# Two-layer attention and mixture-of-experts kernel: the down product moved to the end of the slot, and the upper parts of the turned tokens written by ScalarE

### What is the reference?

```python
# layer 1, attention on xn = layernorm(x)
comb = einsum('bhnd,md->bhnm', dn, proj) - norm_sq
comb = comb - max(comb, axis=-1, keepdims=True)
features = exp(comb) / sqrt(m) + EPS            # of the queries and of the keys
...
# layer 1, experts, for each of C = 2 cycles
gate = xf @ router_W[j] + router_b[j]           # top 2 of 6, softmax over them
h = einsum('nh,ehi->eni', xf, exp_Wup) + exp_bup[:, None, :]
h = silu(einsum('eni,eij->enj', h, exp_Wg) + exp_bg[:, None, :]) * h
eo = einsum('eni,eih->enh', h, exp_Wdown) + exp_bdown[:, None, :]
combined = einsum('ne,enh->nh', weights, eo)
s = (xf @ share_Wup + share_bup).reshape(-1, NS, I)
s = silu(s @ share_Wg + share_bg) * s
share_out = (s @ share_Wdown + share_bdown).sum(axis=1)
y = residual + combined + share_out
y = y * rsqrt(mean(y * y) + EPS) * norm_w[j]
```

### Which lines change?

On PE, the down product of expert k-2 moves from between the gate and the up product to the end of slot k, behind the attention's products of that slot; the biases' product goes with it. Only the down product of expert 7, for which `gather` waits, stays where it was. ScalarE reads the turned tokens twice from `ps_m`: it writes `x_hi` and then `curt`. GpSimd no longer makes `x_hi`, only `x_lo`, and waits for both.

```diff
             def halve(r):
 
+                pool.wait_ge(hi_ready, r.b + 1 + BASE)
+                carry_wait(core, pool)
                 pool.wait_ge(read[TURN], r.b + 1 + BASE)
                 carry_wait(core, pool)
-                pool.tensor_copy(x_hi[:, r.side, r.cyc], curt[:, r.side, r.cyc]).then_inc(hi_ready, 1)
-                pool.wait_ge(hi_ready, r.b + 1 + BASE)
                 pool.tensor_tensor(x_lo[:, r.side, r.cyc], curt[:, r.side, r.cyc], x_hi[:, r.side, r.cyc].bitcast(F32),
                                    ALU.subtract).then_inc(lo_ready, 1)
...
             def turn(r):
-                move(r, TURN, curt[:, r.side, r.cyc], ps_m[:, :])
+                act.wait_ge(made[TURN], r.b + 1 + BASE)
+                act.activation(x_hi[:, r.side, r.cyc], ps_m[:, :], ACT.Copy).then_inc(hi_ready, 1)
+                act.activation(curt[:, r.side, r.cyc], ps_m[:, :], ACT.Copy).then_inc(read[TURN], 1)
...
                 if run:
                     gate(run, k)
                 r, x = behind(k, 2, prev, run)
-                if r:
+                if r and x == STEPS - 1:
                     down_step(r, x)
-                    if x == NS - 1:
-                        biases(r)
                 if run:
                     up(run, k)
                 if k == 0 and prev:
...
                     comb(run, {0: 0, 1: 1, 2: 2, 4: 3}[k])
                 if run and k in (3, 6):
                     turn_q(run, k // 6, nxt if k == 6 else None)
+                if r and x < STEPS - 1:
+                    down_step(r, x)
+                    if x == NS - 1:
+                        biases(r)
```

### What did one profiled run look like?

One profiled execution on the slowest core, in us unless ns is written; L12 is line 12 of the kernel. 1 busy time (PEld: TensorE's weight loads), 2 busy tenths in 40 slices (PEclk: granted clock), 3 DMA queues, 4 the chain that ended last, 5 costly groups with the idle time before them and its releaser, 6 DMA issues.

```text
span 2146.3 us, 45648 instructions
## 1 busy us (share of the span) xinstructions
PE 1808.2 (84%) x12976; PEld 1339.5 (62%) x12976; DVE 1765.1 (82%) x3794; ACT 1139.4 (53%) x1822; POOL 589.3 (27%) x835
## 2 busy tenths in 40 slices
PE   7122999999999995976998999989989889899997
PEld 6111555655555653764776777767767667677775
DVE  6675888888888882436998999999999989989997
ACT  3000455555555553423665666656656666566575
POOL 3002344444444443013131221230312211302210
PEclk9999999999999997997999999999999999999999
DMA  6001333333333321642332332323333323332322
GB/s 237 30 0 50 108 104 103 105 109 104 97 103 105 105 82 40 181 124 67 93 94 77 99 93 75 100 75 93 92 89 95 90 79 92 87 89 82 102 80 70
DMA packets 162672, 198.52 MB, mean 92 GB/s; under 512 B 18704, under 2 KB 105712, under 8 KB 162272
## 3 DMA queue, kind: packets, MB, share of 16 engines
q1 hardware_dynamic: 158368, 188.17, 29.7%
q0 software_dynamic: 4160, 8.53, 1.6%
HBM read 125.15 MB, written 54.53 MB: 84 GB/s over the span
## 4 chain that ended last, share of the span: by engine, by line
PE 23%; DVE 21%; issue 7%; ACT 2%; DVEq 1%; POOL 1%; DMA 1%; ACTq 0%; POOLq 0%; SPq 0%
PE s_ps_d L2027 7%; DVE s_gh L1659 5%; DVE s_gh L1669 4%; DVE s_h L1674 2%; PE s_ps_c L1941 2%; DVE s_fmax L1694 2%; PE s_ps_u L134 2%; PE s_ps_u L136 1%; PE s_ps_u L135 1%; PE s_ps_n L1973 1%; PE s_ps_c L1932 1%; PE s_ps_g L134 1%; PE s_ps_d L2036 1%; DVE s_acc L1679 1%; PE s_ps_g L136 1%
## 5 line engine op out<-in xcount | busy, mean ns | idle before, releaser
L813 DVE TENSOR_REDUCE a_mx<-a_ps_a 128x2 f32<-128x512 f32 x512 | 328.5, 683 | 73.4 <-PE a_ps_a L975 69.6
L909 ACT ACTIVATE a_ex<-a_ps_s 128x1024 f32<-128x1024 f32 x256 | 261.9, 1024 | 184.9 <-PE a_ps_s L996 182.0
L2027 PEld LDWEIGHTS s_ps_d<-pack,s_h 128*128 128x128 f32 x2048 | 259.8, 194 | 107.6 <-DVE s_h L1674 60.2
L2027 PE MATMUL s_ps_d<-pack,s_h 128*128 128x128 f32 x2048 | 288.5, 284 | 39.4 <-DVE s_h L1674 22.8
L1811 ACT ACTIVATE s_h<-s_ps_u,s_half_ub 128x512 f32<-128x512 f32 x256 | 176.4, 689 | 203.8 <-PE s_ps_u L136 203.8
L1816 ACT ACTIVATE s_th<-s_ps_g,s_half_b 128x512 f32<-128x512 f32 x256 | 174.7, 682 | 102.0 <-PE s_ps_g L136 62.6
L975 PE MATMUL a_ps_a<-a_kz,a_qs 128*128 128x512 f32 x512 | 186.6, 430 | 23.1 <-DMA a_kz<-a_ks 12.7
L1659 DVE SCALAR_TENSOR_TENSOR s_gh<-s_ps_g,s_gate_b,s_h 128x512 f32<-128x512 f32 x256 | 190.6, 744 | 13.9 <-issue 10.4
L996 PE MATMUL a_ps_s<-a_qm,a_kz 128*128 128x256 f32 x1024 | 191.2, 309 | 0.0
L1011 PE MATMUL a_ps_o<-a_ex,a_vs 128*32 128x256 f32 x2048 | 163.6, 391 | 3.4 <-ACT a_ex L909 1.3
L1694 DVE TENSOR_REDUCE s_fmax<-s_ps_c 128x16 f32<-128x1024 f32 x128 | 155.4, 1214 | 6.0 <-PE s_ps_c L1941 6.0
(11 more groups left out here) (325 smaller groups left out, 3808.2 us busy)
## 6 DMA issues: line engine op xcount, KB each, us to landing
s_wide_w<-wide_dram SPq DMA_DIRECT2D x192, 256.0 KB, 3.5
s_rows<-kq_dram SPq DMA_DIRECT2D x96, 256.0 KB, 4.3
stack<-a_halves SPq DMA_DIRECT2D x64, 256.0 KB, 2.0
a_kz<-a_ks SPq DMA_DIRECT2D x256, 64.0 KB, 2.1
a_ks<-stack SPq DMA_DIRECT2D x96, 128.0 KB, 2.7
a_qs<-stack SPq DMA_DIRECT2D x96, 128.0 KB, 2.6
kq_dram<-s_kq_hi SPq DMA_DIRECT2D x32, 256.0 KB, 3.2
kq_dram<-s_kq_lo SPq DMA_DIRECT2D x32, 256.0 KB, 3.4
```

Source lines behind the costliest of these rows:

```text
L813: dve.tensor_reduce(mx[:, r.par, t, 4 * g + 2 * jp:4 * g + 2 * jp + 2], ps_a[place % 2][:, :].rearrange("p (h k) -> p h k", h=2), AX.X, AL ...
L909: act.activation(ex[:, u % 2], ps_s[u % 2][:, :].rearrange("p (j q) -> p j q", j=4), ACT.Exp).then_inc(exped, 1)
L2027: last = pe.matmul(ps_d[:, tiles(t)], h2[:, x % 2, tiles(t)], step(x)[4], start=x == 0 and t == 0, stop=x == STEPS - 1 and t == GROUP - 1, ...
```

### What were the times without the change?

| | before |
|---|---|
| median of 3 runs | 2148.65 us (2144.7 to 2149.87) |
| profiled execution, its own time | 2148.12 us |
| profiled execution, span | 2146.3 us |
| PE busy | 1808.2 us (84%) |
| VectorE (DVE) busy | 1765.1 us (82%) |
| ScalarE (ACT) busy | 1139.4 us (53%) |
| GpSimd (POOL) busy | 589.3 us (27%) |

### What was expected?

VectorE was taken to bound the kernel; of at most 16.8 us of its waits for PE, only the 10.0 us at the lower rows counted. 2148.65 - 10.0 = 2138.65 us, predicted as 2138 us, range 2126 to 2149 us.

### Did it help?

The edit hardly moved the run time (+0.37%).

| | before | after |
|---|---|---|
| median of 13 runs each | 2149.87 us (2142.5 to 2156.33) | 2158.75 us (2152.03 to 2165.74) |
| profiled execution, its own time | 2148.12 us | 2153.74 us |
| profiled execution, span | 2146.3 us | 2151.9 us |
| PE busy | 1808.2 us | 1776.2 us |
| VectorE busy | 1765.1 us | 1760.8 us |

The kernel became slower: the ratio of the times is 1.0037, with a 95% interval of 1.002 to 1.0054. The prediction had 2138 us, with a range that ended at 2149.

What follows compares the result with a forecast made beforehand.

Steps and rivals of the forecast that it cites:

- What it said of the bound: Second layer, 1100 to 1500 us: VectorE bounds, busy 369.07 of 400 us; PE's freed time counts only where VectorE waited.
- The step that failed: Slot 5: without its down product (1.16 us) ahead, ScalarE starts about 1 us sooner; VectorE's idle 0.27 us should vanish.
- the idea of the prediction: Each slot: the down product (1.16 us) goes behind feature and key products, its factor then ready, which frees PE.
- GpSimd's copy: GpSimd loses one copy of 0.61 us per run, ScalarE gains about that; both have room, so neither counts.
- The strongest way to the other side: ScalarE's doubled move delays tanh and upper rows 0.6 us; VectorE waits 0.3 us more per run; about 2158 us; slower 0.05.

### Why was the prediction wrong?

**What it said of the bound was right.** VectorE is the nearly full engine of the second layer (369.07 of 400 us busy before), and PE's time only counts where VectorE waits for it: over the whole span PE was busy 1776.2 us instead of 1808.2, and the kernel took no less.

**Words used from here on.** A run is what lies between two gathers of VectorE. Of every four, the first two are plain; in the third and fourth VectorE also takes the moments and the norm of new tokens. The q-turn is PE's product in slots 3 and 6 that turns the queries' features. The feature products are those in slots 0, 1, 2 and 4 from which VectorE forms the features. "The keys" are PE's product of keys and queries in slot 5.

**The step that failed: what stands ahead of the keys.** The prediction reasoned that the product of keys and queries would start about 1 us sooner, because slot 5's down product (1.16 us) no longer stands before it, and took the whole 10.0 us that VectorE waited at the lower rows as gain. It looked at slot 5 alone. PE took up the keys 16.43 us after the gather instead of 16.11, so 0.32 us later and not 1 us sooner, and VectorE's wait there grew to 13.5 us.

**The main cause.** The moved down products no longer fill the time in which PE waits for VectorE: PE's waits for VectorE's reading of `ps_c` rose from 21.5 to 107.9 us, and PE's order alone made the kernel 9.5 us slower. In slots 1 to 4 the attention's products on PE wait until other engines have read the one tile `ps_c`, or until VectorE has normed the next tokens. Before, the down products stood ahead of those waits and filled them. From the gather to the keys PE's only idle time above 0.05 us was 0.54 us, ahead of slot 2's down product, which waits for the gather itself. Before, in the thirteenth run (the gather starts at 1465.48 us; start us, us, instruction, idle before):

```profile
1466.30 1.13 PE L2027 MATMUL s_ps_d<-pack,s_h 128*128 128x128 f32 x8 [0.54 <-DVE s_acc L1679]
...
1468.61 0.74 PE L1941 MATMUL s_ps_c<-s_stack_p,s_rows 128*128 128x256 f32 x4
...
1470.08 1.16 PE L2027 MATMUL s_ps_d<-pack,s_h 128*128 128x128 f32 x8
1471.17 1.15 PE L2036 MATMUL s_ps_d<-pack,s_wt 8*128 8x128 f32 x8
...
1473.05 1.04 PE L1952 MATMUL s_ps_c<-pack,s_feat 128*128 128x128 f32 x8
...
1481.59 1.03 PE L1932 MATMUL s_ps_c<-s_curt,s_kqt 128*128 128x256 f32 x4
```

The change put the down products, and the biases' product (1.15 us) with them, behind the waits. PE then stood idle for 1.93 us in that stretch of the thirteenth run, and for 2.61 us in the fourteenth. From slot 2's feature product on it still had the same products to do before the keys. After, in the thirteenth run (the gather starts at 1467.45 us):

```profile
1470.58 0.74 PE L1943 MATMUL s_ps_c<-s_stack_p,s_rows 128*128 128x256 f32 x4 [1.01 <-DVE s_feat L1696]
1471.16 1.05 PE L2029 MATMUL s_ps_d<-pack,s_h 128*128 128x128 f32 x8
...
1474.53 1.09 PE L1954 MATMUL s_ps_c<-pack,s_feat 128*128 128x128 f32 x8 [0.92 <-DVE s_feat L1696]
1475.45 1.06 PE L2029 MATMUL s_ps_d<-pack,s_h 128*128 128x128 f32 x8
1476.44 1.15 PE L2038 MATMUL s_ps_d<-pack,s_wt 8*128 8x128 f32 x8
...
1483.88 1.03 PE L1934 MATMUL s_ps_c<-s_curt,s_kqt 128*128 128x256 f32 x4
```

The feature product waits 1.01 us with the down product ready behind it, the q-turn 0.92 us with another one and the biases behind it, and from 1474.53 us on PE works without a stop until the keys. The feature product of slot 2 starts 3.13 us after the gather in both kernels, so the first wait costs the keys nothing. The 0.92 us before the q-turn do count, and 0.60 us of them come back. As an estimate, about 0.5 us of that are shorter products: where the up product follows the gate product directly its first part takes 408 ns on average instead of 483, and each of the three down products takes 1.05 us instead of 1.16. That leaves the keys 0.32 us later and each plain run 0.25 to 0.31 us longer.

**The runs that show it.** With PE's order changed alone the kernel took 2159.72 us (ratio 1.0046) and the plain runs 33.94 us, with ScalarE's part alone 2149.38 us (0.9994) and 33.64 us. With only slot 3's down and bias products moved behind the q-turn, the plain runs took 34.84 us and the kernel 2189.24 us (1.0169); much of that came with half clock in the third runs, of which the one at full clock took 37.53 us, as before. With the down products of slots 2, 3 and 4 put back and those of slots 5, 6, 7 and 0 left late, PE's only idle time was again the 0.54 us for the gather, the keys started 15.16 us after it, VectorE's wait vanished in the plain runs, these took 33.28 us, and the kernel 2130.37 us against 2147.96 (0.9917). With slot 4's down product late as well, the plain runs took 33.50 us and the kernel 2142.97 us (0.9977). Of the 17.0 us between the trace of the fastest kernel and that of before, 5.2 come from the plain runs, and 4.7 from third runs that were as short with ScalarE's part alone. So the idea of the prediction holds where the moved product has no wait ahead of it, and turns over where it has one. With slot 3's down and bias products put back alone the kernel took 2146.66 us (0.9977) and the plain runs stayed at 34.08 us: slot 2's late down product then delayed slot 3's up product, ScalarE stood 1.65 us for it, and its reading of the turned features held up slot 4's feature product by 0.73 us.

**What the prediction left out: the clock.** In the third and fourth runs VectorE has more to do ahead of the features, and PE's idle time before the q-turn grew from 0.97 to 2.55 us in the third ones. At that place the granted clock falls to 0.5 in some runs, which is 1.2 instead of 2.4 GHz. Here is the same stretch of two third runs after, the first at full clock, the second not, and then the q-turn and the down product of each:

```profile
1110.50:1115.50 5.00, 4.57 (x30) 3.81 (x30) 4.76 (x14) 3.60 (x4) 0.87 (x1) 1.00 0.16 39
1256.10:1261.10 5.00, 4.58 (x24) 4.34 (x24) 4.76 (x14) 3.09 (x3) 0.86 (x1) 0.66 0.15 38
```

```profile
1110.93 1.09 PE L1954 MATMUL s_ps_c<-pack,s_feat 128*128 128x128 f32 x8 [2.56 <-DVE s_feat L1696]
1111.86 1.06 PE L2029 MATMUL s_ps_d<-pack,s_h 128*128 128x128 f32 x8
...
1256.52 1.96 PE L1954 MATMUL s_ps_c<-pack,s_feat 128*128 128x128 f32 x8 [2.55 <-DVE s_feat L1696]
1258.27 1.82 PE L2029 MATMUL s_ps_d<-pack,s_h 128*128 128x128 f32 x8
```

Third runs without it took 36.85 to 36.87 us, the three with it 37.47 or 37.48. The longer idle time alone does not explain the fall. With 0.97 us of it the clock fell at the same place in two of the seven third runs before, and in four of seven with ScalarE's part alone. What the runs do show is the price: in those two kernels the third runs with a fall were as long as those without (37.54 us, and 36.86 to 36.89), and in the kernel after each fall cost 0.6 us. In the fourth runs the clock fell at the q-turn in two of seven before, with 0.72 us idle, and in all seven after, with 2.33 us. In the layer the half-clock time was 51.2 us against 27.3. The Trainium skill, "TensorE: Matmul & The Clock Gate", section "Why this matters for your kernels", advises against idle gaps of TensorE above about 3 us between bursts of matmuls. Here the clock fell also where the longest gap at that place was 2.55 us or 0.97 us, in some runs and not in others. How much of the measured 8.9 us hangs on the clock in the executions that were not profiled is not shown.

**What it took for nothing: GpSimd's copy.** The prediction held that the copy of 0.61 us that GpSimd loses would not count. In PE's old order it counted in every third run: with ScalarE's part alone those took 36.88 us instead of 37.54. VectorE's product `s_gh` beside GpSimd's subtraction took 1.16 us instead of 1.80, and all of VectorE's work behind it came about 0.65 us sooner. Over seven runs this is 4.6 us; in the total of that kernel, 0.06% below before, it cannot be told from noise. What it is worth in the full change is not shown: with PE's order changed alone, where GpSimd still makes the copy, the two third runs at full clock took 36.97 and 36.98 us, against 36.85 to 36.87 with the full change.

**The strongest way to the other side** had the right time, about 2158 us, and the wrong reason: it blamed ScalarE's doubled move, which costs the plain runs nothing when made alone (33.64 us). That the number came true is luck.

### What carries over to other kernels?

Before moving a product to a later place on an in-order engine, list what waits between the old place and the new one: work that is ready and stands ahead of a wait fills it, and behind the wait it is paid for twice, once as idle time and once as work. Count the whole stretch from the last handoff to the product that the bounding engine waits for, not the slot alone in which the change looks good, and move only those pieces that cross no wait. Where TensorE's clock falls now and then, ask also whether TensorE has slack there: here a fall cost nothing in the old order and 0.6 us with the products moved behind the wait.

### What did the runs show of the hardware that was not expected?

A VectorE operation with two operands in SBUF took longer while GpSimd subtracted two SBUF tiles, and in the rows below it ended only behind GpSimd. In a third run before, VectorE's product `s_gh` (0.69 us when alone) took 1.80 us beside GpSimd's `s_x_lo`:

```profile
1122.38 1.80 DVE L1669 SCALAR_TENSOR_TENSOR s_gh<-s_th,s_gh 128x512 f32<-128x512 f32 x1
...
1121.66 0.62 POOL L1451 CAST s_x_hi<-s_curt 128x512 fp32r<-128x512 f32 x1
1122.37 1.26 POOL L1453 TENSOR_TENSOR s_x_lo<-s_curt,s_x_hi 128x512 fp32r<-128x512 f32 x1
```

With ScalarE writing the upper parts and PE's order untouched, GpSimd has no copy to make first, starts its subtraction sooner against VectorE, and the overlap is shorter:

```profile
1127.22 1.16 DVE L1669 SCALAR_TENSOR_TENSOR s_gh<-s_th,s_gh 128x512 f32<-128x512 f32 x1
...
1126.52 1.29 POOL L1453 TENSOR_TENSOR s_x_lo<-s_curt,s_x_hi 128x512 fp32r<-128x512 f32 x1
```

In both, VectorE ends 0.55 to 0.57 us after GpSimd (1124.18 against 1123.63, and 1128.38 against 1127.81). The Trainium skill, "SBUF — State Buffer", section "Who interferes with whom", says that a VectorE instruction with two SBUF inputs contends with a GpSimd instruction that reads SBUF; the trace agrees, with up to 1.11 us lost in one operation.
